# A graph-attention kernel: reordered head, the rows without neighbours on VectorE, and 55 unread TensorE products

### What is the reference?

```python
h = relu(layernorm(x))                          # x: 4096 x 128
H = h @ W_fc + b_fc
s_src, s_dst = H @ w_att[:d], H @ w_att[d:]
scores = where(adj > 0, s_src[:, None] + s_dst[None, :] + b_att, -1e9)
out = x + softmax(scores, axis=1) @ H           # adj: 4096 x 4096 int32
```

### What does the change do?

In the head, the loads of x and of the first adjacency halves alternate, and the last part of x comes after the third pair. The masks of units 0 to 2 lie between the steps of the layer norm in another order. TensorE multiplies zeros into a bank that nobody reads, 15 times ahead of its first product and 40 times after the three small ones. GpSimd's two instructions per block for the rows without neighbours are replaced by four on VectorE, as the last block had them already. At the end, the denominators' bank is copied by ScalarE, and the result of block 6 comes after the last masks.

```diff
+        unread = mask_16[:, MASKS - 1, 0:2 * P, 1]
+        ps_unread = bank[:, 7, 0:2 * P]
@@ sync
-            for k in range(2):
+            def load_x(k):
                 tiles = slice(*STAGES[k])
                 sp.dma_start(x_sb[:, tiles, :], x_v[:, tiles, :]).then_inc(x_landed[k], 16)
+
             for i in range(2):
+                load_x(i)
                 half = slice(i * 4 * BLOCK, (i + 1) * 4 * BLOCK)
                 sp.dma_start(ring[:, 0, half], adj_g[0][0][:, half]).then_inc(first_landed[i], 16)
+            load_x(2)
             for pair in range(1, LAST_PAIR):
-                if pair < 3:
-                    tiles = slice(*STAGES[pair + 1])
-                    sp.dma_start(x_sb[:, tiles, :], x_v[:, tiles, :]).then_inc(x_landed[pair + 1], 16)
...
+                if pair == 2:
+                    load_x(3)
@@ gpsimd
+            nc.gpsimd.memset(mask[:, MASKS - 1, 0:2 * P].bitcast(F32), 0.0).then_inc(unread_set, 1)
...
-            pool.wait_ge(mean_H_ready, 1)
-            for g, (b0, width) in enumerate(GROUPS[:LAST_GROUP]):
-                pool.wait_ge(is_empty_ready, g + 1)
-                for b in range(width):
...
-                    nc.gpsimd.tensor_tensor(empty_rows, mean_H[:].unsqueeze(1).to_broadcast([P, PER, D]),
-                                            empty.to_broadcast([P, PER, D]), ALU.mult).then_inc(empty_rows_ready, 1)
-                    pool.wait_ge(empty_rows_ready, b0 + b + 1)
-                    nc.gpsimd.tensor_tensor(rows, rows, empty_rows, ALU.add).then_inc(empty_rows_added, 1)
@@ scalar
+            def copy_den(g):
+                act.wait_ge(fours_done, (FIRST[g] + COUNT[g]) // 4)
+                if g > 0:
+                    act.wait_ge(den_in_psum, g)
+                nc.scalar.copy(den_rows[:], bank[:, DEN_BANK, :]).then_inc(den_rows_ready, 1)
+
             for g, (b0, width) in enumerate(GROUPS):
+                if g == LAST_GROUP:
+                    copy_den(g)
                 for b in range(width):
...
@@ vector, mask_unit
+                if n == MASKS - 1:
+                    dve.wait_ge(unread_done, 1)
@@ vector, head
             deviations(0, between_0)
...
             scores(0, dot_of(3))
+            mask_quarter(0, 0)
+            row_weights(0)
+            mask_quarter(0, 1)
+            mask_quarter(0, 2)
+            split(0)
+            mask_quarter(0, 3)
+            split(1)
             deviations(1, between_1)      # holds the quarters of units 1 and 2, and split(2)
...
             row_weights(1)
-            mask_unit(2)
+            mask_unit(3)
             split(3)
-            mask_unit(3)
+            mask_unit(4)
+            mask_unit(5)
             deviations(2, between_2)
@@ vector, result_of
-                if g == LAST_GROUP:
-                    for m in range(PER):
-                        row = x_sb[:, k * PER + m, :]
-                        last = nc.vector.scalar_tensor_tensor(out=row, in0=mean_H[:], scalar=is_empty[:, g, m:m + 1], in1=row,
-                                                              op0=ALU.mult, op1=ALU.add)
-                    link(last)
-                else:
-                    dve.wait_ge(empty_rows_added, k + 1)
+                for m in range(PER):
+                    row = x_sb[:, k * PER + m, :]
+                    at = m * width + b
+                    last = nc.vector.scalar_tensor_tensor(out=row, in0=mean_H[:], scalar=is_empty[:, g, at:at + 1], in1=row,
+                                                          op0=ALU.mult, op1=ALU.add)
+                link(last)
@@ vector, the end
-                    if local in (4, 5, 6):
+                    if local in (4, 5):
                         result_of(1, local - 4, results_ready)
...
-            dve.wait_ge(fours_done, (LAST + 1) // 4)
-            dve.wait_ge(den_in_psum, LAST_GROUP)
-            nc.vector.tensor_copy(den_rows[:], bank[:, DEN_BANK, :]).then_inc(den_rows_ready, 1)
+            result_of(1, 2, results_ready)
             inverse_of(LAST_GROUP)
             result_of(LAST_GROUP, 0, last_results_ready)
@@ tensor
+            def keep_working(count):
+
+                for _ in range(count):
+                    last = nc.tensor.matmul(ps_unread, unread[:, 0:P], unread, start=True, stop=True)
+                return last
+
+            pe.wait_ge(unread_set, 1)
+            keep_working(15)
             pe.wait_ge(w_T_and_a_landed, 16)
...
             nc.tensor.matmul(ps_lines, ones_row[:], line[:], start=True, stop=True).then_inc(lines_in_psum, 1)
+
+            keep_working(40).then_inc(unread_done, 1)
```

More of the change, by code:

```diff
@@ L89, in gnn_kernel @@
         row_sum = weighted[:, 0, :].rearrange("p (t d) -> p t d", t=PER)
-        empty_rows = high_bits[:, 0, :].bitcast(F32).rearrange("p (t d) -> p t d", t=PER)
         ones_over_n = weighted[:, 1, 0:P]
@@ L173, in gnn_kernel @@
         cleared = sem("cleared")
+        unread_set = sem("unread_set")
+        unread_done = sem("unread_done")
         ones_ready = sem("ones_ready")
@@ L208, in gnn_kernel @@
         mean_H_in_psum = sem("mean_H_in_psum")
[L209 to L213, removed]
         neg_min_ready = sem("neg_min_ready")
@@ L321, in _ @@
             nc.gpsimd.partition_all_reduce(neg_min_all[:], neg_min[:], P, RMAX).then_inc(neg_min_all_ready, 1)
-            pool.wait_ge(mean_H_ready, 1)
-            for g, (b0, width) in enumerate(GROUPS[:LAST_GROUP]):
-                pool.wait_ge(is_empty_ready, g + 1)
-                for b in range(width):
-                    pool.wait_ge(x_and_b_ready, b0 + b + 1)
-                    rows = x_sb[:, (b0 + b) * PER:(b0 + b + 1) * PER, :]
-                    empty = is_empty[:, g, 0:width * PER].rearrange("p (m b) -> p m b", b=width)[:, :, b:b + 1]
-                    nc.gpsimd.tensor_tensor(empty_rows, mean_H[:].unsqueeze(1).to_broadcast([P, PER, D]),
-                                            empty.to_broadcast([P, PER, D]), ALU.mult).then_inc(empty_rows_ready, 1)
-                    pool.wait_ge(empty_rows_ready, b0 + b + 1)
-                    nc.gpsimd.tensor_tensor(rows, rows, empty_rows, ALU.add).then_inc(empty_rows_added, 1)
-                    pool.wait_ge(empty_rows_added, b0 + b + 1)
         @block.scalar
@@ L503, in between_0 @@
                     stats_of(4 + i)
-                elif i in (4, 6):
-                    mask_quarter(0, i // 2 - 2)
                 elif i == 5:
                     sum_of_halves(1)
-                elif i == 7:
-                    negative_mean(1).then_inc(means_ready, 1)
-                elif i == 8:
+                elif i == 6:
                     dve.wait_ge(v_rows_ready, 1)
@@ L513, in between_0, with between_1 @@
                                                    op0=ALU.max, op1=ALU.mult, accum_out=dst_square[:])
-                else:
[L515 to L533, removed]
-                else:
-                    stats_of(i - 2)
+                elif i == 7:
+                    negative_mean(1).then_inc(means_ready, 1)
+                elif 8 <= i < 11:
+                    dot_of(i - 8)
+            def between_1(i):
+                if i < 4:
+                    mask_quarter(1, i)
+                elif i == 4:
+                    split(2)
+                elif i < 9:
+                    mask_quarter(2, i - 5)
+                else:
+                    stats_of(i - 1)
             def between_2(i):
@@ L542, in between_3 @@
                 if i < 8:
-                    mask_quarter(11 + i // 4, i % 4)
+                    mask_quarter(13 + i // 4, i % 4)
             def scores(k, last_dot=None):
@@ L573, in inverse_of @@
                 nc.vector.tensor_scalar(is_empty[:, g, 0:count], bank[:, SMALL_BANK, 0:count], 0.0, None,
-                                        ALU.is_equal).then_inc(is_empty_ready, 1)
+                                        ALU.is_equal)
                 nc.vector.tensor_scalar(den[:, 0:count], bank[:, SMALL_BANK, 0:count], TINY, None, ALU.max).then_inc(den_read, 1)
@@ L613, in _ @@
             scores(1, last)
-            for t in range(10, 16):
+            for t in range(11, 16):
                 last = stats_of(t)
@@ L619, in _ @@
             row_weights(1)
-            mask_unit(2)
+            mask_unit(3)
             split(3)
-            mask_unit(3)
+            mask_unit(4)
+            mask_unit(5)
             deviations(2, between_2)
             scores(2)
-            mask_unit(4)
+            mask_unit(6)
             row_weights(2)
[L627 to L632, removed]
+            mask_unit(7)
+            split(4)
+            mask_unit(8)
+            split(5)
+            mask_unit(9)
+            for n in range(10, 13):
+                for t in range(*[(16, 22), (22, 28), (28, 32)][n - 10]):
                     last = stats_of(t)
-                if n == 10:
+                if n == 12:
                     link(last)
@@ L639, in _ @@
             deviations(3, between_3)
```

(16 more changed lines are left out.)

### Where does the old version spend its time?

How to read it: one execution, slowest core, us unless ns; L and a number is a source line. 1 busy time by engine, 2 the same in 40 slices (tenths; PEclk the granted TensorE clock), 3 DMA queues, 4 the chain that set the end, 5 groups by cost and what they waited for, 6 DMA issues and landing times.

```text
span 186.9 us, 2502 instructions
## 1 busy us (share of the span) xinstructions
PE 161.0 (86%) x866; PEld 113.6 (61%) x866; DVE 143.9 (77%) x394; ACT 33.0 (18%) x91; POOL 33.8 (18%) x46
## 2 busy tenths in 40 slices
PE   0508968999879998989899997999999999999960
PEld 0306636867556766556568664686876866977740
DVE  1699999998999667999978769999673935685560
ACT  2344636136067100000050000000000004000010
POOL 2120104000050020000000009990000000199000
PEclk9999997999999999999999999999999999999996
DMA  6999999999999999999999999999999999995102
GB/s 142 403 444 426 438 410 433 438 407 442 429 417 435 424 424 431 424 428 429 415 421 426 431 426 427 421 400 413 435 418 423 436 435 424 410 394 221 60 4 60
DMA packets 8368, 71.61 MB, mean 383 GB/s; under 512 B 929, under 2 KB 1698, under 8 KB 3490
## 3 DMA queue, kind: packets, MB, share of 16 engines
q1 hardware_dynamic: 7776, 71.18, 91.3%
q10 hardware_dynamic: 578, 0.26, 0.5%
HBM read 69.34 MB, written 2.10 MB: 382 GB/s over the span
## 4 chain that ended last, share of the span: by engine, by line
PE 43%; DMA 28%; DVE 22%; issue 3%; ACT 1%; SPq 0%; DVEq 0%
DMA ring<-adj 28%; PE bank L791 16%; PE bank L797 15%; DVE mask L442 7%; PE bank L815 6%; DVE low L465 4%; PE bank L839 4%; DVE mask L451 2%; PE bank L829 1%; DVE weighted L676 1%; DVE low L565 1%; DVE stats L459 1%; ACT weighted L349 1%; DVE rstd L498 1%; DVE x_sb L585 1%
## 5 line engine op out<-in xcount | busy, mean ns | idle before, releaser
L442 DVE TENSOR_SCALAR mask<-ring 128x2048 fp32r<-128x2048 int32 (+1 forms) x67 | 79.5, 1205 | 19.1 <-DMA ring<-adj 10.2
L791 PE MATMUL bank<-mask,high 128*128 128x512 f32 x256 | 81.1, 419 | 14.8 <-DVE mask L442 7.5
L797 PE MATMUL bank<-mask,low 128*128 128x512 f32 x256 | 75.7, 398 | 0.0
L791 PEld LDWEIGHTS bank<-mask,high 128*128 128x128 f32 x256 | 46.8, 194 | 37.3 <-DVE mask L442 16.5
L797 PEld LDWEIGHTS bank<-mask,low 128*128 128x128 f32 x256 | 49.2, 192 | 11.1
L331 POOL TENSOR_TENSOR high_bits<-mean_H,is_empty 128x512 f32<-128x512 f32 x7 | 10.0, 1427 | 81.0 <-DVE is_empty L573 44.5
L388 ACT COPY sums_T<-bank 128x512 f32<-128x512 f32 x8 | 4.2, 597 | 111.7 <-PE bank L797 111.7
L815 PE MATMUL bank<-mask,w_cols 128*32 128x512 bf16 x256 | 19.7, 392 | 0.0
L334 POOL TENSOR_TENSOR x_sb<-x_sb,high_bits 128x512 f32<-128x512 f32 x7 | 13.6, 1936 | 0.6
L815 PEld LDWEIGHTS bank<-mask,w_cols 128*32 128x32 bf16 x256 | 5.9, 95 | 10.8 <-issue 6.4
L594 DVE SCALAR_TENSOR_TENSOR x_sb<-bank,inv_den,x_sb 128x128 f32<-128x128 f32 x32 | 9.0, 341 | 4.2 <-PE bank L839 3.0
(11 more groups left out here) (80 smaller groups left out, 61.7 us busy)
## 6 DMA issues: line engine op xcount, KB each, us to landing
ring<-adj SPq DMA_DIRECT2D x18, 2048.0 KB, 15.9
ring<-adj SPq DMA_DIRECT2D x16, 1536.0 KB, 10.9
ring<-adj SPq DMA_DIRECT2D x3, 1024.0 KB, 9.3
out<-x_sb SPq DMA_DIRECT2D x7, 256.0 KB, 13.0
x_sb<-x SPq DMA_DIRECT2D x1, 1024.0 KB, 16.4
ring<-adj SPq DMA_DIRECT2D x4, 256.0 KB, 14.7
x_sb<-x SPq DMA_DIRECT2D x2, 256.0 KB, 3.7
x_sb<-x SPq DMA_DIRECT2D x1, 512.0 KB, 10.1
```

The lines of the kernel that those rows point to most:

```text
L442: nc.vector.tensor_scalar(mask[:, n % MASKS, 0:cols], ring[:, n // 2 % RING, n % 2 * cols:(n % 2 + 1) * cols], 0.0, None, ALU.is_gt).then_ ...
L791: nc.tensor.matmul(bank[:, b, :], high[:, t, :], mask[:, n % MASKS, cols], start=(t == 0), stop=False)
L797: last = nc.tensor.matmul(bank[:, b, :], low[:, t, :], mask[:, n % MASKS, cols], start=False, stop=(t == T - 1))
```

### How long did it take before?

| | before |
|---|---|
| time, median of 3 | 188.67 us (188.51 to 188.70) |
| profiled execution | 188.76 us, span 186.9 us |
| TensorE busy | 161.0 us (86%) |
| VectorE busy | 143.9 us (77%) |
| ScalarE, GpSimd busy | 33.0 and 33.8 us |
| HBM read | 69.34 MB |
| chain that ended last | PE 43%, DMA 28%, DVE 22% |
| ScalarE copy of one bank (L388) | 597 ns each |

### What did the forecast say?

It took loads to bound the kernel until 88.55 us, then VectorE's masks, then TensorE from 117.93 us to the tail. Terms of -0.5 and -0.1 gave -0.6 us of 188.67: 188.0 us, range 187.0 to 188.8.

### What happened to the run time?

Change in run time: -0.32%.

The changed kernel took 187.93 us (187.47 to 189.18) against 188.71 us (188.01 to 189.78) for the kernel before: a ratio of 0.9968, with the interval 0.9954 to 0.9981. That is 0.3% faster, 0.6 us by the ratio.

What follows compares the result with a forecast made beforehand.

Steps and rivals of the forecast that it cites:

- the main term: Masks after the mean of H, no longer slowed by GpSimd, let TensorE finish four units earlier: 0.5 us gained.
- two terms put at nothing: Head: new order, warmer TensorE and 55 products counted 0; tail: mask before last loses lead, but no wait expected.
- The cause: Masks after the mean of H: GpSimd's empty-row work slows them, 1.82 us each against 0.95, so TensorE waits until 117.93 us.
- Its size: TensorE starts four units at about 113.5 us, 1.38 us each, ending at 119.05 instead of 119.59: 0.5 us gained.
- The head at 0: Head: new order, warmer TensorE and 55 products mostly vanish into the wait for a load until 88.55 us: 0.
- No wait in the tail: Tail: VectorE's added row instructions nearly use up the lead of the mask before last, but cause no wait.
- The way that it named to the slow side: Last masks: two blocks' results between them, 1.14 us longer each, make TensorE wait; 2.3 us added, time 190.3 us.
- The copy on ScalarE at 0.1 us: End of kernel: ScalarE copies the denominators in 0.60 us instead of VectorE's 0.69, 0.1 us gained.

### Why was the prediction right, and which of its steps were not?

The forecast was 188.0 us, 0.6 us faster; the kernel took 187.93 us, 0.3% faster. That the sum came out so close is in part luck: by the traces the main term was three times as large as forecast, and two terms put at nothing took most of the surplus back.

- **The cause.** The prediction said that GpSimd's two instructions per block slow VectorE's masks and that TensorE waits for those. That is right, and it is the main cause of the gain: without them six masks took 5.39 us instead of 10.94. With that work put back into space that nobody reads, the masks took 10.95 us again and the kernel 195.32 us. These 7.4 us are more than the masks' part, as VectorE's four new instructions per block were slowed too, in two of the seven blocks. The Trainium skill, page "SBUF — State Buffer", section "SBUF: two separate sides", says that VectorE and GpSimd share one pair of SBUF ports, that whichever instruction starts first holds the pair for its whole length, and that a VectorE instruction needs it if it runs in a two-port mode, or if it has two SBUF inputs while GpSimd's instruction reads SBUF. The traces agree on the forms: beside GpSimd four instructions with both inputs in SBUF went from 1.13 us to 3.01 and 5.02, a mask of 1536 columns went from 0.95 to 1.82, and four that take their first input from PSUM stayed at 1.11 to 1.13. That the pair is held for a whole instruction was not measured here.
- **Its size.** The prediction gave it 0.5 us, by counting four units, each one step of masks and products, after VectorE copied the mean of H. One of them had its mask already, made before the copy, so three were left: from the predicted 113.5 us, at 1.38 us each, they end at 117.6. With the rows moved alone, TensorE came to the following denominators at 117.96 us instead of 119.59: 1.63 us.
- **The head at 0.** This step failed for its reason. It was to vanish in the wait for loads. With the new head alone the kernel took 189.37 us, 0.4% slower: TensorE waited 3.07 us for the high part of the weighted rows of tile 16, whose stage of the layer norm now stands behind two more masks, and group 1 was late by 0.8 us. In the changed kernel the wait for loads is gone from the chain, and what makes group 1 late is TensorE itself. After the same wait, of 3.06 us, it works from 61.70 us to the start of group 1 without a gap. It comes to the next denominators 4.8 us late (70.52 against 65.74 us), and has not caught up at the last ones of group 0 (96.07 against 95.29). Without the 55 products, and with a granted clock of 1.00 instead of 0.54 from 61 to 64 us, it had nearly caught up by unit 28 (86.80 against 86.52 us), but then waited 1.03 us for the mask of unit 30, whose load landed late, and was no earlier at group 1. Yet in the changed kernel the head costs nothing that can be measured (187.93 us, and 188.05 with the old head). The traces suggest that the tail would take that lead anyway, but no run shows this apart.
- **No wait in the tail.** The prediction saw the lead of the next-to-last mask shrink and expected no wait. There was one of about 0.3 us in the changed kernel (172.96 to 173.46 us for a product that otherwise takes 0.23 us of the chain). The way that it named to the slow side is real, though smaller than its 190.3 us (its own terms add up to 190.4): with the rows moved but the tail left alone, three results of 2.3 us stood between the last masks and the kernel took 188.92 us, no faster than before. The rows and the tail together took 188.05 us (0.9973, 0.9958 to 0.9989), the tail alone 188.35 (0.9989, 0.9976 to 1.0003). So the rows gain nothing without the new tail, and the prediction had booked all but 0.1 us to them. The last two intervals overlap, so what the rows add to the tail is likely but not measured apart.
- **The copy on ScalarE at 0.1 us** was right: from the last denominators to the last rows it took 3.27 us (176.43 to 179.70) instead of 3.39.

The account of the changed kernel, by its trace: +0.75 us at the start of group 1, -1.46 us by unit 11, +0.17 us in the tail up to the last denominators (176.43 against 176.97 us), -0.12 us in the copy. The sum is -0.66 us up to the last block's rows, and the ratio of the times says -0.6. That they agree so well is chance: the spans of the two traced executions differ by 1.1 us, and the 0.4 us behind the last block's rows are not explained.

Two things stay open. One is why single loads land late. The loads follow each other: those of 2 MB land 4.9 us apart as a rule, but one now and then 5.8 or 5.9 us after the one before it. Ahead of group 1 it was the load of units 30 and 31. It landed at 90.3 us in the changed kernel and at 90.4 without the 55 products, 5.9 us after the load before it, and in the kernel before at 89.6, 4.9 us after. In the tail it was the load of units 64 and 65, in the changed kernel, in the two with the rows moved and the old head, and in the one with the new head alone; the mask of unit 68 then waits until 164.98 to 165.56 us. In the kernel before and with the new tail alone that load was not late, and the mask starts at 164.29 and 164.03 us. So it is not the rows' move alone that brings it. The late loads were issued 13 us or more before they landed, so a late issue does not explain them, and no run isolated what does. The other is how much the tail can still give back: the result of block 5 was not moved behind the last masks too.

### What carries over to other kernels?

When work moves off an engine, count two gains apart: its own time, and the time that it took from the engine beside it. Then follow the lead down to the end, since work put between the last inputs and the last products can eat it all. Moving work away from GpSimd paid here only when one of three results was also taken out from between the last masks. Before a reordered head is called free, look for the step that the other engine will need next: more masks ahead meant later weights.

### What was not expected of the hardware?

- How much VectorE loses beside GpSimd depends on the form of its instruction. Four with two SBUF inputs took up to 5.02 us instead of 1.13; a mask from SBUF to SBUF took 1.82 instead of 0.95; four with the first input in PSUM, 1.11 to 1.13 in either case. In the kernel before, only the last kind of row instruction ran beside GpSimd, which hid how dear the others are. GpSimd loses too: its two instructions took 1.65 and 1.88 us beside the masks, 1.05 and 1.28 us at the shortest.
- TensorE's clock after an idle stretch differed between kernels with the same wait. After 3.06 us without work at 61 us, the four products took 2.05 us in the changed kernel, with a granted clock of 0.54 from 61 to 64 us, close to the level of 1.2 GHz; without the 55 products the same wait was followed by 1.17 us and a clock of 1.00. The time of the kernel was the same, 187.93 and 187.95 us.
